# Conditional residual kernel: the load of W as two halves of 64 partitions on two queues

## The chip, the cores and the metric

The kernel runs on one core of a Trainium2 chip. The metric is the device time of one execution in microseconds (us); lower is better. Everything is float32 except the masks and indices, which are int32.

## The reference, cut to what matters

```python
# x (32, 32, 512), W (512, 512), b (512,), coeff (32,), mask (32, 512, 512) int32, weights (16, 32, 32)
def L0(x, W, b, coeff, mask):
    output = einsum('bsi,oi->bso', x, W) + b
    sign = (2 * mask - 1).astype(float32)
    diff = einsum('bsi,bio->bso', x, sign)
    return output + diff * coeff[:, None, None]

def L1(x, weights, condition):
    return einsum('bct,bcd->bdt', x, weights[condition])

x = x + L0(x, W, b, condB_coeff, mask)
x = x + L1(x, weights, itok_B_0_15)
```

The masks are 32 matrices of 1 MB each and W is one more; x is 2 MB and the output 2 MB.

## The kernel before, in words

The kernel is written with explicit semaphores: each engine has a block of its own, and instructions on an engine run in the order written.

**Loads.** SyncE (SP) issues, one behind the other, W (`w_in`, 1 MB, 128 partitions of 8 KB, L144), the two halves of x (`x_in`, L146), masks 0 and 1 as one transfer (L148), then a mask each (L153). There are 8 mask slots (`raw`); from mask 8 on SP waits for `acc_done` of the batch that held the slot. The last mask comes in three pieces (L157). Behind them SP issues the stores of `y`, a group of four batches each (L161), and the last group in two parts (L163, L165). ScalarE (ACT) issues four small loads on its own queue: `cond_row`, the coefficients into `row`, `bias_row` (L211 to L213), and, after GpSimd has cleared its tile, the condition weights `cw` (L215).

**Preparation.** GpSimd (POOL) builds an identity `ident` and `ones_w`, an identity that is added to W transposed (L184, L186), then clears `cw` (L189). TensorE (PE) waits for `ones_w_ready` and `w_landed`, transposes W with 16 matmuls (L307), waits for `row_ready` of VectorE (DVE; it needs all three small loads) and broadcasts the coefficients (L312), and transposes the halves of x (L316). DVE makes the one-hot rows, the coefficients and `wT` (L256, L258, L263). PE then broadcasts the bias (L335) and picks each batch's condition weights (L339).

**Main loop.** Four batches are a group, eight groups in all. Per batch DVE turns the mask into coefficient-scaled signs (`sgn`, L270), PE accumulates x times `wT` (L347) and x times `sgn` (L352) into `acc`, ACT copies `acc` to `x1` (L231), and PE multiplies `x1` by the batch's condition weights (L357). DVE finishes a group with the bias (L274), and SP stores it.

The W tile is the first part of `x1`, and `x_in` is the last part of `sgn`. The lines around the change that the printed functions don't explain by themselves:

```python
w_in = x1[:, 0:T, :]
w_v = W.rearrange("(p q) i -> p q i", q=T)
```

Of the kernel before, what the change touches and what calls it, by code (L numbers as in the profile page):

```python
# [11 lines left out]
P = 128  # L12


def cond_resid_kernel(
# [35 lines left out]
    w_v = W.rearrange("(p q) i -> p q i", q=T)  # L51
    cw_v = weights.rearrange("n c d -> n (c d)")

    with ExitStack() as ctx:
# [6 lines left out]
        def sem(name):  # L61
            return ctx.enter_context(nc.semaphore(name))
# [8 lines left out]
        w_in = x1[:, 0:T, :]  # L71
# [31 lines left out]
        w_landed = sem("w_landed")  # L103
# [37 lines left out]

        @block.sync
        def _(sp):
            sp.dma_start(w_in, w_v).then_inc(w_landed, 16)  # L144
            for n in range(2):
                sp.dma_start(x_in[:, n, :], x_v[n, :, :]).then_inc(x_landed[n], 16)  # L146

            sp.dma_start(raw[:, 0:2, :], mask_v[0:2, :, :].rearrange("b p e -> p b e")).then_inc(mask_landed[0], 16)  # L148
            for b in range(2, B - 1):
                if b >= SLOTS:  # L150

                    sp.wait_ge(acc_done, b - SLOTS + 1)
                sp.dma_start(raw[:, b % SLOTS, :], mask_v[b, :, :]).then_inc(mask_landed[b % SLOTS], 16)  # L153
            sp.wait_ge(acc_done, B - SLOTS)
            for n, (t0, t1) in enumerate(PIECES):
                lo, hi = D * t0, D * t1
                sp.dma_start(raw[:, SLOTS - 1, lo:hi], mask_v[B - 1, :, lo:hi]).then_inc(piece_landed[n], 16)  # L157

            for g in range(LAST):
                sp.wait_ge(y_ready, g + 1)  # L160
                sp.dma_start(out_v[g, :, :], y[:, g, :]).then_inc(stored, 16)  # L161
            sp.wait_ge(y_ready, G)
            sp.dma_start(out_v[LAST, 0:P - S, :], y[0:P - S, LAST, :]).then_inc(last_stored, 16)  # L163
            sp.wait_ge(y_ready, G + 1)
            sp.dma_start(out_v[LAST, P - S:P, :], y[P - S:P, LAST, :]).then_inc(last_stored, 16)  # L165
            sp.wait_ge(stored, 16 * LAST)
            sp.wait_ge(last_stored, 32)
# [40 lines left out]

        @block.scalar
        def _(act):  # L210
            act.dma_start(cond_row[:, :], cond.unsqueeze(0)).then_inc(small_landed, 16)  # L211
            act.dma_start(row[:, B:2 * B], coeff.unsqueeze(0)).then_inc(small_landed, 16)
            act.dma_start(bias_row[:, :], bias.unsqueeze(0)).then_inc(small_landed, 16)  # L213
            act.wait_ge(cw_zero, 1)
            act.dma_start(cw[0:P:GAP, :], cw_v).then_inc(cw_landed, 16)  # L215

            def copy_x(n, t, banks):
                act.wait_ge(xtr_done, T * n + t + 2)
                nc.scalar.activation(xT[:, t:t + 2, D * n:D * n + D], banks, ACT.Copy).then_inc(xT_act, 1)  # L219

            copy_x(0, 0, mix[:, :, :])
            copy_x(0, 2, gat[:, :, :])
            copy_x(1, 0, acc[:, 0:2, :])
            copy_x(1, 2, acc[:, 2:T, :])
            act.wait_ge(bias_done, 1)
            nc.scalar.activation(bias_all[:, :], gat[:, 0, :], ACT.Copy).then_inc(bias_ready, 1)

            def evacuate(b):

                act.wait_ge(acc_done, b + 1)  # L230
                return nc.scalar.activation(x1[:, b % SLOTS, :], acc[:, b % BG, :], ACT.Copy)  # L231

            for b in range(B - 3):
                evacuate(b).then_inc(x1_ready, 1)
            evacuate(B - 3)
            act.wait_ge(piece_landed[1], 16)
            nc.scalar.activation(sgn[:, SLOTS - 1, 2 * D:3 * D], raw[:, SLOTS - 1, 2 * D:3 * D], ACT.Identity,
                                 bias=minus_c[:, B - 1:B], scale=twice_c[:, B - 1:B]).then_inc(x1_ready, 1)
            evacuate(B - 2).then_inc(x1_ready, 1)
            act.wait_ge(acc_done, B)  # L240
            for lo, done, count in [(0, x1_ready, 1), (D // 2, staged, BG // 2)]:
                nc.scalar.activation(x1[:, SLOTS - 1, lo:lo + D // 2], acc[:, BG - 1, lo:lo + D // 2], ACT.Copy)\
                    .then_inc(done, count)
# [57 lines left out]
        def _(pe):  # L301

            pe.wait_ge(ones_w_ready, 1)
            pe.wait_ge(w_landed, 16)
            for t in range(T):
                for q in range(T):
                    last = nc.tensor.transpose(acc[:, t, :].rearrange("p (a q) -> p q a", q=T)[:, q, :],  # L307
# [104 lines left out]
```

## Time and profile before

| | |
|---|---|
| median of 3 runs | 99.05 us (98.79 to 99.28) |
| the profiled execution's own time | 99.34 us |
| its span | 97.0 us |
| granted TensorE clock | 0.995 of full |
| busy share of the span | PE 89%, DVE 56%, ACT 27%, POOL 25% |
| DMA | 38.88 MB, 401 GB/s over the span |

The span runs from the first to the last recorded instruction of the profiled execution; its own time is 2.34 us longer, and lies 0.29 us above the median of the unprofiled runs. Times in the rows are counted from the span's start. A wait is the idle time of an engine ahead of an instruction, with what ended it. A DMA's time to landing is counted from its issue.

### The profile page before, as it was taken

What the parts mean: (1) busy time and instruction counts of PE and PEld (TensorE: products, weight loads), DVE (VectorE), ACT (ScalarE), POOL (GpSimd) and SP (SyncE); (2) the same over time, 40 slices, a digit from 0 to 9 for tenths busy, and PEclk for the clock granted to TensorE, in tenths of its full rate; (3) what the DMA queues carried; (4) which work ended last, traced back from release to release, by engine and by line L of the source; (5) the groups of instructions that cost most, each with busy time, mean ns of one, the idle gap of its engine ahead of it and who ended that gap; (6) DMA issues with size and microseconds to landing.
All of it is one profiled execution on the core that took longest, in us unless ns stands there. A gap on an engine that the chain in (4) does not pass through costs nothing.

```text
span 97.0 us, 1596 instructions
## 1 busy us (share of the span) xinstructions
PE 86.6 (89%) x664; PEld 34.5 (36%) x664; DVE 54.6 (56%) x49; ACT 25.9 (27%) x40; POOL 24.7 (25%) x31
## 2 busy tenths in 40 slices
PE   0059979999999999999999999999999997999970
PEld 0058965123334324432523253333313531433120
DVE  0010734998209951994495567558556755586441
ACT  0005169004042222223122404042222222222520
POOL 6980030008305600830091038005100600000000
PEclk9999999999999999999999999999999999999998
DMA  2999999999999999999999999999999999999994
GB/s 27 385 420 419 426 412 422 422 429 422 419 419 422 426 422 426 415 419 426 422 429 409 422 426 426 426 412 419 426 429 422 419 412 426 429 412 391 403 380 113
DMA packets 6520, 38.88 MB, mean 401 GB/s; under 512 B 742, under 2 KB 742, under 8 KB 2167
## 3 DMA queue, kind: packets, MB, share of 16 engines
q1 hardware_dynamic: 6480, 38.80, 97.4%
q10 hardware_dynamic: 38, 0.07, 0.2%
q14 instruction: 2, 0.01, 0.0%
HBM read 36.77 MB, written 2.10 MB: 401 GB/s over the span
## 4 chain that ended last, share of the span: by engine, by line
PE 68%; DMA 16%; DVE 6%; POOL 5%; issue 1%; ACT 1%; POOLq 0%
PE acc L347 24%; PE acc L352 23%; DMA raw<-in_mask_Bx4096x_ik_dram 16%; PE mix L357 9%; PE acc L307 4%; PE mix L339 4%; DVE wT L263 2%; PE acc L316 2%; POOL y L186 2%; PE gat L373 2%; POOL y L184 2%; DVE y L274 2%; DVE sgn L270 1%; PE gat L335 1%; PE gat L312 1%
## 5 line engine op out<-in xcount | busy, mean ns | idle before, releaser
L270 DVE TENSOR_SCALAR sgn<-raw,coeffs 128x2048 f32<-128x2048 int32 (+2 forms) x33 | 43.4, 1341 | 14.0 <-DMA raw<-in_mask_Bx4096x_ik_dram 13.8
L347 PE MATMUL acc<-wT,x_now 128*32 128x512 f32 x256 | 38.8, 598 | 0.0
L352 PE MATMUL acc<-sgn,x_now 128*32 128x512 f32 x256 | 37.5, 594 | 0.8 <-ACT x L231 0.7
L231 ACT ACTIVATE x<-acc 128x512 f32<-128x512 f32 x31 | 18.5, 598 | 54.6 <-PE acc L352 54.6
L203 POOL COPY x_now<-xT 128x512 f32<-128x512 f32 x8 | 10.8, 1349 | 39.0 <-DVE y L274 37.7
L352 PEld LDWEIGHTS acc<-sgn,x_now 128*32 128x32 f32 x256 | 9.9, 109 | 19.2 <-issue 12.7
L274 DVE SCALAR_TENSOR_TENSOR y<-bias_all,gat,mix 128x512 f32<-128x512 f32 (+2 forms) x9 | 6.8, 754 | 16.3 <-PE mix L357 16.2
L357 PE MATMUL mix<-x,w_now 128*32 128x512 f32 (+1 forms) x80 | 15.2, 514 | 0.0
L347 PEld LDWEIGHTS acc<-wT,x_now 128*32 128x32 f32 x256 | 9.3, 109 | 11.3 <-issue 9.1
L206 POOL COPY w_now<-w 128x128 f32<-128x128 f32 x8 | 8.1, 1018 | 7.8 <-DVE w L284 7.8
L307 PE MATMUL acc<-ident,x 128*128 128x128 f32 x16 | 3.7, 421 | 6.0 <-POOL y L186 6.0
L357 PEld LDWEIGHTS mix<-x,w_now 128*32 128x32 f32 x80 | 4.4, 108 | 12.5 <-ACT x L231 9.9
L307 PEld LDWEIGHTS acc<-ident,x 128*128 128x128 f32 x16 | 3.3, 224 | 6.0 <-POOL y L186 6.0
L373 PEld LDWEIGHTS gat<-ones,w_now 32*128 32x128 f32 x16 | 2.3, 182 | 6.7 <-POOL x_now L203 3.4
L249 DVE TENSOR_SCALAR wrap<-cond_row 1x32 f32<-1x32 int32 x1 | 0.3, 279 | 6.6 <-DMA bias_row<-in_L_cond_b_dram 6.6
L339 PE MATMUL mix<-x,onehot 128*128 128x512 f32 x4 | 3.7, 1055 | 0.0
L219 ACT ACT_TABLE_LOAD x1 | 1.3, 1283 | 7.4 <-POOL x L189 7.4
L373 PE MATMUL gat<-ones,w_now 32*128 32x1 f32 x16 | 3.0, 256 | 0.0
L316 PE MATMUL acc<-ident,sgn 128*128 128x128 f32 x16 | 2.2, 289 | 0.6 <-DVE wT L263 0.6
L263 DVE TENSOR_TENSOR wT<-acc,y 128x1024 f32<-128x1024 f32 x2 | 2.3, 1214 | 0.0
L316 PEld LDWEIGHTS acc<-ident,sgn 128*128 128x128 f32 x16 | 2.0, 211 | 0.8 <-issue 0.8
L219 ACT ACTIVATE xT<-acc 128x1024 f32<-128x1024 f32 x2 | 2.0, 1025 | 0.8 <-PE acc L316 0.8
(32 smaller groups left out, 21.6 us busy)
## 6 DMA issues: line engine op xcount, KB each, us to landing
raw<-in_mask_Bx4096x_ik_dram SPq DMA_DIRECT2D x29, 1024.0 KB, 14.9
sgn<-in_x_dram SPq DMA_DIRECT2D x2, 1024.0 KB, 8.1
raw<-in_mask_Bx4096x_ik_dram SPq DMA_DIRECT2D x1, 2048.0 KB, 13.9
out_dram<-y SPq DMA_DIRECT2D x7, 256.0 KB, 15.4
x<-in_L_cond_W_dram SPq DMA_DIRECT2D x1, 1024.0 KB, 5.0
raw<-in_mask_Bx4096x_ik_dram SPq DMA_DIRECT2D x1, 512.0 KB, 16.1
raw<-in_mask_Bx4096x_ik_dram SPq DMA_DIRECT2D x2, 256.0 KB, 16.4
out_dram<-y SPq DMA_DIRECT2D x1, 192.0 KB, 2.1
```

Of the source, the lines that this page charges most:

```text
L203: nc.gpsimd.tensor_copy(x_now[:, g % 2, :, :], xT[:, :, P * g:P * g + P]).then_inc(staged, BG // 2)
L206: nc.gpsimd.tensor_copy(w2_now[:, g % 2, :].rearrange("p (b d) -> p b d", b=BG), w2[:, BG * g:BG * g + BG, :]).then_inc(staged, BG // 2)
L231: return nc.scalar.activation(x1[:, b % SLOTS, :], acc[:, b % BG, :], ACT.Copy)
L270: return nc.vector.tensor_scalar(sgn[:, b % SLOTS, lo:hi], raw[:, b % SLOTS, lo:hi], twice_c[:, b:b + 1], minus_c[:, b:b + 1], ALU.mult, A ...
L274: nc.vector.scalar_tensor_tensor(y[p0:p1, g, :], bias_all[p0:p1, :], gat[p0:p1, g % 2, 0:1], mix[p0:p1, g % 2, :], ALU.mult, ALU.add).then ...
L307: last = nc.tensor.transpose(acc[:, t, :].rearrange("p (a q) -> p q a", q=T)[:, q, :], w_in[:, q, :].rearrange("p (a t) -> p t a", t=T)[:, ...
L316: last = nc.tensor.transpose(bank.rearrange("p (i r) -> p r i", r=T)[:, r, :], x_in[:, n, D * r:D * r + D].rearrange("p (a t) -> p t a", t ...
L339: last = nc.tensor.matmul(mix[:, n, :], onehot[:, :, :].rearrange("n t b -> n (t b)"), cw.rearrange("n (c d) -> n d c", c=C)[:, n * NCOND: ...
L347: nc.tensor.matmul(acc[S * t:S * t + S, j, :], x_now[:, g, t, S * j:S * j + S], wT[:, t, :], start=True, stop=False)
L352: last = nc.tensor.matmul(acc[S * t:S * t + S, j, :], x_now[:, g, t, S * j:S * j + S], sgn[:, BG * g + j, D * t:D * t + D], start=False, s ...
L357: return nc.tensor.matmul(mix[S * j:S * j + S, g, lo:hi], w2_now[:, g, C * j:C * j + C], x1[:, BG * g + j, lo:hi], start=True, stop=True)
L373: nc.tensor.matmul(gat[:, g, 0:1], w2_now[0:C, g, :], ones[0:C, 0:1], start=True, stop=True)
```

## The change

W's transfer of 128 partitions on SP's queue is replaced by two transfers of 64 partitions, the lower on SP's queue and the upper on ACT's, each the first that its queue issues. Both raise `w_landed` by 16, and PE waits for 32.

```diff
@@ @block.sync
-            sp.dma_start(w_in, w_v).then_inc(w_landed, 16)
+            sp.dma_start(w_in[0:P // 2, :, :], w_v[0:P // 2, :, :]).then_inc(w_landed, 16)
             for n in range(2):
                 sp.dma_start(x_in[:, n, :], x_v[n, :, :]).then_inc(x_landed[n], 16)
@@ @block.scalar
         def _(act):
+            act.dma_start(w_in[P // 2:P, :, :], w_v[P // 2:P, :, :]).then_inc(w_landed, 16)
             act.dma_start(cond_row[:, :], cond.unsqueeze(0)).then_inc(small_landed, 16)
@@ @block.tensor
             pe.wait_ge(ones_w_ready, 1)
-            pe.wait_ge(w_landed, 16)
+            pe.wait_ge(w_landed, 32)
```

## Rows read from the trace of the kernel before

**Rows 1.** Stretches: length; busy us of each engine; PEclk, DMA share, GB/s.
```profile
2.00:5.98 3.98, 0.00 (x0) 0.00 (x1) 0.00 (x0) 0.00 (x0) 3.83 (x5) 1.00 0.84 344
5.98:20.00 14.02, 13.39 (x59) 8.99 (x59) 7.06 (x9) 5.86 (x6) 1.80 (x3) 1.00 1.02 424
54.80:70.70 15.90, 15.90 (x136) 5.97 (x134) 9.62 (x8) 4.18 (x7) 4.67 (x4) 1.00 1.01 421
70.70:94.11 23.41, 22.48 (x186) 7.51 (x175) 14.14 (x13) 6.86 (x12) 1.83 (x2) 1.00 1.02 415
```

**Rows 2.** DVE by time, late: start us, us, instruction, idle before it.
```profile
78.17 1.35 DVE L270 TENSOR_SCALAR sgn<-raw,coeffs 128x2048 f32<-128x2048 int32 x1 [1.10 <-DMA raw<-in_mask_Bx4096x_ik_dram]
80.66 1.35 DVE L270 TENSOR_SCALAR sgn<-raw,coeffs 128x2048 f32<-128x2048 int32 x1 [1.14 <-DMA raw<-in_mask_Bx4096x_ik_dram]
83.14 1.35 DVE L270 TENSOR_SCALAR sgn<-raw,coeffs 128x2048 f32<-128x2048 int32 x1 [1.14 <-DMA raw<-in_mask_Bx4096x_ik_dram]
...
90.71 0.55 DVE L270 TENSOR_SCALAR sgn<-raw,coeffs 128x512 f32<-128x512 int32 x1 [0.49 <-DMA raw<-in_mask_Bx4096x_ik_dram]
```

**Rows 3.** Timeline of all engines, late, PE's rows.
```profile
71.00 1.04 PE L352 MATMUL acc<-sgn,x_now 128*32 128x512 f32 x8
72.20 1.07 PE L352 MATMUL acc<-sgn,x_now 128*32 128x512 f32 x8 [0.16 <-DVE sgn L270]
80.44 1.04 PE L352 MATMUL acc<-sgn,x_now 128*32 128x512 f32 x8
82.15 1.06 PE L352 MATMUL acc<-sgn,x_now 128*32 128x512 f32 x8 [0.67 <-ACT x L231]
90.39 2.08 PE L352 MATMUL acc<-sgn,x_now 128*32 128x512 f32 x16
```

**Rows 4.** PE by time, the start and the first groups.
```profile
5.98 3.69 PE L307 MATMUL acc<-ident,x 128*128 128x128 f32 x16 [5.98 <-POOL y L186]
9.60 0.68 PE L312 MATMUL gat<-row,ones 1*128 1x64 f32 x2
...
21.72 1.04 PE L347 MATMUL acc<-wT,x_now 128*32 128x512 f32 x8
22.58 1.04 PE L352 MATMUL acc<-sgn,x_now 128*32 128x512 f32 x8
...
25.60 1.90 PE L352 MATMUL acc<-sgn,x_now 128*32 128x512 f32 x16
```

**Rows 5.** POOL by time, the start.
```profile
4.01 1.91 POOL L186 TENSOR_SCALAR_AFFINE_SELECT y<-y 128x2048 f32<-128x2048 f32 x1
```

**Rows 6.** DVE by time, the start.
```profile
6.57 0.28 DVE L249 TENSOR_SCALAR wrap<-cond_row 1x32 f32<-1x32 int32 x1 [6.57 <-DMA bias_row<-in_L_cond_b_dram]
6.88 0.18 DVE L252 SCALAR_TENSOR_TENSOR row<-cond_row,wrap 1x32 f32<-1x32 int32 x1
```

**Rows 7.** SP's queue by time: start us, us, line, transfer, count.
```profile
0.73 0.40 SPq L144 DMA_DIRECT2D x<-in_L_cond_W_dram  x1
1.19 0.89 SPq L146 DMA_DIRECT2D sgn<-in_x_dram  x2
```

**Rows 8.** ACT's queue by time, in the same columns.
```profile
0.73 0.52 ACTq L211 DMA_DIRECT2D cond_row<-in_itok_B_dram  x1
1.28 0.21 ACTq L212 DMA_DIRECT2D row<-in_condB_coeff_dram  x1
1.52 0.26 ACTq L213 DMA_DIRECT2D bias_row<-in_L_cond_b_dram  x1
6.85 0.55 ACTq L215 DMA_DIRECT2D x<-in_L_cond_weights_dram  x1
```

**Rows 9.** Time to landing: W's line, then the two halves of x.
```profile
DMA to landing us min/median/max: 5.0/5.0/5.0
...
DMA to landing us min/median/max: 7.0/8.1/9.1
```

**Rows 10.** Time to landing of the 29 single masks (L153).
```profile
DMA to landing us min/median/max: 11.4/14.9/25.3
```

**Rows 11.** DMA packets that start at 1.7 to 1.85, then 2.4 to 2.8 us.
```profile
q1 hardware_dynamic: 8, 0.07, 391.7%
...
q1 hardware_dynamic: 8, 0.07, 42.5%
```

**Rows 12.** ACT's queue (q10) packets: 1.6 to 1.7, 4.9 to 5.4, 5.7 to 6.3 us.
```profile
q10 hardware_dynamic: 2, 0.00, 1.2%
...
q10 hardware_dynamic: 2, 0.00, 0.3%
...
q10 hardware_dynamic: 2, 0.00, 1.0%
```

## The prediction

> **What bounds the kernel now.** I read the stretches first. From 5.98 us to the end of PE's work at 94.11 the 16 DMA engines are busy all the time (share 1.01 to 1.02, 415 to 424 GB/s), and PE is busy nearly all the time too [rows 1]. Two engines at full share can't both be what sets the end, so the waits must decide. In the late part DVE starts a mask's conversion at 78.17, 80.66 and 83.14 us, each time after 1.1 us of idle that the mask's landing ends [rows 2]. The distance is 2.485 us per 1 MB. That is the pace of the transfers: 128 descriptors of 8 KB on 16 DMA engines are 8 packets per engine, so 0.31 us per packet.
>
> PE's rows say whether it keeps up. Blocks of 8 matmuls follow each other every 0.86 us (21.72 to 22.58) [rows 4], although each is listed as longer. The block at 72.20 comes 1.20 us after the one at 71.00, so PE stood 0.34 us; the one at 82.15 comes 1.71 us after 80.44, so it stood 0.85 us. The view puts the second stall down to ACT, but the conversion from 80.66 ended at 82.01, and PE went on at 82.15 [rows 2, 3]: it is again a late mask. The last 16 take 2.08 us against 1.90 in an early group, 0.18 more [rows 3, 4]; there the last piece of the last mask is converted from 90.71 to 91.26. So PE has 0.34 + 0.85 + 0.18 = 1.37 us in hand over the transfers. The end is set by the DMA stream: its start, its bytes, its pace, and then a tail behind the last piece. I also asked whether a late PE would hold the stream back, since a mask is issued only when its slot is free. The shortest time from issue to landing of a mask is 11.4 us [rows 10], against 2.5 us of its own packets and roughly 1 us of latency, so some 7 us of work stand before each in the queues. An issue that is 1 or 2 us late changes no landing.
>
> **What the change removes and adds.** Step 1, bytes. The same 1 MB goes to the same 128 partitions in packets of 8 KB. If each half uses all 16 engines, an engine has 4 + 4 packets instead of 8: no change to its 2.5 us. One more completion write per engine is added; the bound from above is one small packet each, far below 0.1 us. I take 0.
>
> Step 2, SP's queue. W's issue (0.40 us) becomes one of half the descriptors; the two halves of x follow at 1.19 [rows 7]. If it gets shorter, x's descriptors arrive up to 0.2 us earlier. They queue behind W's packets anyway (x lands 7.0 and 9.1 us after issue [rows 9]), so this is worth 0 to the stream.
>
> Step 3, ACT's queue. A first issue on it takes 0.40 to 0.52 us, and the three small loads (0.52, 0.21, 0.26) move back by about 0.5 us, to end near 2.3 instead of 1.78 [rows 7, 8]. The next thing on ACT is the load of the condition weights at 6.85, which waits for POOL, so 4.5 us of idle cover the issues. Behind the issues stands the queue itself: the small loads' packets now have 4 packets of W ahead of them. Of the six packets of the small loads, two moved at 1.6 to 1.7 us, before W, two at 4.9 to 5.4 and two at 5.7 to 6.3 [rows 12], so bias landed at about 6.5 and DVE started at 6.57 [rows 6]. Now all six come behind W, interleaved with x: by the row's spacing (four packets in about 1 us) I put them one x packet (0.31 us) apart, at 5.2 to 7.1, and DVE's start at about 7.6 instead of 6.57. Its two instructions take 0.49 us to 7.06 now, to 8.1 then. PE asks for them at 9.60, behind W's 16 transposes [rows 4]: hidden, with 1.5 us to spare, and 1.37 us more behind that.
>
> Step 4, W's landing. W is issued at 0.73 and lands 5.0 us later, at 5.7 [rows 7, 9]. PE starts at 5.98, released by POOL's L186, which ends at 5.92 [rows 4, 5]. An earlier W is therefore worth nothing to PE. A later one has 0.2 us before PE notices and 1.37 us more before the end does: the time moves only if W lands after about 7.3. On ACT's queue the upper half is issued at the same 0.73, up to 0.12 us slower than on SP's (0.52 against 0.40); x's descriptors come at 1.19 plus the same latency. If the rings take turns, the upper half ends after W's eight packets and one or two of x: 0.3 to 0.6 us late, 6.0 to 6.3. PE then starts 0 to 0.4 us late. I take 0.3, and 0 at the end, since the 1.37 us cover it.
>
> Step 5, the start of the stream, the one term that reaches the end undiminished. No packet of W starts before 1.7 us. Eight start at 1.7 to 1.85, occupying 3.917 x 0.15 x 16 = 9.4 engine-us, 1.18 us each; the other eight start at 2.4 to 2.8 and take 0.425 x 0.4 x 16 = 2.7 engine-us, 0.34 each [rows 11]. So both groups finish their first packet at much the same moment, near 2.9 us. Either data simply doesn't arrive earlier after an idle start, and the change does nothing; or the delays belong to writing 128 descriptors, and halves written in parallel bring data sooner. Bounds: 0 at one end; at the other all engines start at 1.75 and need 0.34 us, ready at 2.1, 0.8 us sooner. On the side of a loss, two queues that share the writing could start 0.1 to 0.2 us later: ACT's first issue took 0.12 us longer than SP's for one single descriptor. I take 0, because the long packets and the short ones end together, which looks like one common moment rather than a queue of writes.
>
> The sum: 0 + 0 + 0 + 0 + 0. The profiled execution keeps its 97.0 span and 99.34 us, and against the median, 0.29 us below it, that is 99.05. I say 99.0, as a possible gain of step 5 under 0.2 us is a little likelier than a loss. A change under 0.5% (0.5 us) is about what a measurement of this kernel can't tell from none.
>
> **The rivals.** (A) *The upper half waits behind x.* If an engine serves SP's ring for long before it looks at ACT's, x's first half goes first. For it speaks that the coefficient load, issued at 1.28, moved no packet until after 4.9 us, when W was through [rows 8, 12]. Against it, that it then went ahead of nearly all of x, although x was issued at 1.19, and that the upper half is issued together with the lower. Price: 8 packets, 2.5 us; W lands at 8.2 to 8.3, PE starts 2.3 us late, 1.37 are covered, and 0.9 us remain: 99.95. It decides only past 7.3.
> The Trainium skill, "DMA: Bandwidth & Descriptors", section "Queues, rings and completion order", says that an engine takes turns between rings by packets in its own sense, about 9 to 17 descriptors each, and drains one before it switches. By that rule SP's ring could give its four W packets and then half or all of x's eight before ACT's ring is seen, which is rival A's case and its 99.95. The four small packets that moved in two pairs half a microsecond apart, with x between them, speak against so coarse a turn.
>
> (B) *The stream starts earlier* by step 5's upper bound. All landings move 0.5 to 0.8 us forward, PE has 1.37 us of stalls to give up, so the end follows in full: 98.25 to 98.55, say 98.4. For it: eight engines got their first packet 0.7 us after the others. Against it: the common end of the first packets.
>
> (C) *The small loads become the bound.* If each needs a turn behind 8 packets of x (2.5 us each, from 5.2), bias moves at about 10.3 and lands at about 10.8, PE's L312 comes at 11.3 instead of 9.60, 1.7 us late; 1.37 are covered, 0.3 remain: 99.4, still no change by the bound. Behind masks 0 and 1 in one transfer (16 packets, 5 us) it would be another 2.5 us: 101.9. It decides once bias lands after 10.5.
>
> **How the numbers follow.** No change 0.74 (the forecast, C's mild form and small forms of A and B). A in full 0.10, C's heavy form 0.03, other losses such as a later start of the stream 0.02: slower 0.15. B 0.10, other 0.01: faster 0.11. Range: step 5's likely gain below gives 98.45, A's 99.95 above is cut a little, as less than 0.1 lies there: 98.45 to 99.8. The forecast's own range, from the spread of the three runs, is 98.7 to 99.4.
>
> **What would show it.** Right: DVE's late conversions still wait on masks and still come 2.485 us apart, at the same times within 0.2 us; PE's stalls at 72, 82 and 90 us sum to 1.37 minus PE's late start; PE starts at 6.0 to 6.4, now possibly released by W. A shows as PE's first wait ended by the W transfer near 8.2. B shows as first packets that end before 2.5 us and a conversion at 80.66 that starts at 80.2 or before. C shows as PE idle ahead of L312, with DVE's L249 after 9. The forecast is wrong if the first packets' common end is a matter of descriptors after all, or if ACT's ring is served in turns of a whole transfer.

## The result and the profile after

The changed kernel takes 101.08 us (median of 5 runs, 100.91 to 101.15) against 99.25 us before in the same session: a ratio of 1.0197, with a 95% interval of 1.017 to 1.0224. It is about 2 us slower, and the interval is well clear of no change. All ratios in this document compare executions in the chip's usual, faster state, and the few that fell into a slower one are left out. The forecast was 99.0 us, within 98.45 to 99.8, so it was wrong.

The stretches of the changed kernel, in the columns of [rows 1] (length; busy us of PE, PEld, DVE, ACT, POOL; PEclk, DMA share, GB/s):

```profile
2.00:5.98 3.98, 0.00 (x0) 0.00 (x0) 0.00 (x0) 0.00 (x0) 3.83 (x5) 1.00 1.04 239
5.98:20.00 14.02, 11.08 (x55) 8.58 (x56) 4.90 (x8) 5.87 (x6) 1.80 (x3) 1.00 1.00 391
54.80:70.70 15.90, 15.90 (x135) 5.50 (x127) 9.73 (x9) 4.18 (x7) 4.69 (x4) 1.00 1.02 425
70.70:94.11 23.41, 22.10 (x186) 7.65 (x186) 14.42 (x13) 6.67 (x11) 1.83 (x2) 1.00 1.01 415
```

Read the last two columns together. From 2 to 5.98 us the DMA engines are as busy as ever (1.04), yet they move 239 GB/s where they moved 344. Later they run at 425 and 415, against 421 and 415 before. Busy time alone would have hidden this: the share counts the whole time that a packet takes, however slowly its bytes move.

The packets say it more sharply. These are the rows of data packets that start at 3.0 to 3.8 us and at 4.8 to 5.8 us (queue: packets, MB, their time as a share of 16 engines):

```profile
q1 hardware_dynamic: 20, 0.16, 96.0%
...
q10 hardware_dynamic: 31, 0.25, 116.1%
```

In the first, SP's half: 0.96 x 0.8 x 16 / 20 = 0.61 us per packet. In the second, ACT's half: 1.161 x 1.0 x 16 / 31 = 0.60 us. Before, a packet of 8 KB took 0.31. In each of these stretches only one of the two queues has packets: but for a short overlap near 4 us, the halves were served one behind the other, each at half pace.

DVE's late conversions, in the columns of [rows 2]:

```profile
82.80 1.35 DVE L271 TENSOR_SCALAR sgn<-raw,coeffs 128x2048 f32<-128x2048 int32 x1 [1.14 <-DMA raw<-in_mask_Bx4096x_ik_dram]
85.29 1.35 DVE L271 TENSOR_SCALAR sgn<-raw,coeffs 128x2048 f32<-128x2048 int32 x1 [1.14 <-DMA raw<-in_mask_Bx4096x_ik_dram]
...
92.85 0.55 DVE L271 TENSOR_SCALAR sgn<-raw,coeffs 128x512 f32<-128x512 int32 x1 [0.48 <-DMA raw<-in_mask_Bx4096x_ik_dram]
```

The pace is unchanged, 2.49 us per mask, and every landing is 2.14 us later: 80.66 became 82.80, and 90.71 became 92.85. The span grew by as much, from 97.0 to 99.1. PE, in the columns of [rows 3] and [rows 4]:

```profile
8.13 3.44 PE L308 MATMUL acc<-ident,x 128*128 128x128 f32 x16 [8.13 <-DMA x<-in_L_cond_W_dram]
...
72.66 1.04 PE L353 MATMUL acc<-sgn,x_now 128*32 128x512 f32 x8
74.36 1.07 PE L353 MATMUL acc<-sgn,x_now 128*32 128x512 f32 x8 [0.65 <-DVE sgn L271]
...
82.59 1.04 PE L353 MATMUL acc<-sgn,x_now 128*32 128x512 f32 x8
84.30 1.06 PE L353 MATMUL acc<-sgn,x_now 128*32 128x512 f32 x8 [0.66 <-ACT x L232]
...
92.53 2.08 PE L353 MATMUL acc<-sgn,x_now 128*32 128x512 f32 x16
```

PE starts 2.15 us late, now released by W. The first block of the main loop, before and after, shows what is left of that:

```profile
19.98 1.07 PE L347 MATMUL acc<-wT,x_now 128*32 128x512 f32 x8
```

```profile
21.62 1.06 PE L348 MATMUL acc<-wT,x_now 128*32 128x512 f32 x8
```

It comes 1.64 us late, as the preparation ahead of it took 13.49 us in this execution against 14.00. The stream is 2.14 us late, 0.50 more. So PE now stands longer than before: 1.70 - 0.86 = 0.84 us (0.34 before), 1.71 - 0.86 = 0.85 us, and again 0.18 us in the last 16 matmuls, 1.87 us instead of 1.37. At the end it waits for masks, as before, and what made the kernel longer is the late stream and not PE's late start. The chain of waits lists 7.26 us of the W transfer at its head, but W delayed both PE's start and the stream behind it, by nearly the same time, and the chain names only the first. DVE's first small instruction and the loads behind W, in the columns of [rows 6] and [rows 9], SP's half of W first and then x:

```profile
10.11 0.17 DVE L250 TENSOR_SCALAR wrap<-cond_row 1x32 f32<-1x32 int32 x1 [10.11 <-DMA bias_row<-in_L_cond_b_dram]
```

```profile
DMA to landing us min/median/max: 7.3/7.3/7.3
...
DMA to landing us min/median/max: 9.1/10.2/11.3
```

W was complete at 0.73 + 7.3 = 8.0 us instead of 5.7. This view gives the 7.3 to SP's half and 4.9 to ACT's, but both halves raise the same semaphore; by the packets above it was ACT's half that came second.

### The profile page after: what moved, and what is told of

It reads as the page before. It is cut to its first block, busy times and chain, and to the rows that moved or that the text cites. A ratio compares the mean times of both kernels' runs of the same rounds, so it can differ in the third digit from the quotient of the medians.

```text
span 99.1 us, 1597 instructions
## 1 busy us (share of the span) xinstructions
PE 85.9 (87%) x664; PEld 33.9 (34%) x664; DVE 54.1 (55%) x49; ACT 25.9 (26%) x40; POOL 23.7 (24%) x31
## 4 chain that ended last, share of the span: by engine, by line
PE 66%; DMA 24%; DVE 6%; issue 1%; ACT 1%
PE acc L348 23%; PE acc L353 22%; DMA raw<-in_mask_Bx4096x_ik_dram 17%; PE mix L358 8%; DMA x<-in_L_cond_W_dram 7%; PE mix L340 4%; PE acc L308 3%; DVE wT L264 2%; PE acc L317 2%; PE gat L374 2%; DVE y L275 2%; DVE sgn L271 1%; PE gat L336 1%; ACT x L232 1%; PE gat L313 0%
## 5 line engine op out<-in xcount | busy, mean ns | idle before, releaser
L206 POOL COPY w_now<-w 128x128 f32<-128x128 f32 x8 | 7.2, 895 | 8.1 <-DVE w L285 8.1
```

The lines of the kernel that those rows point to most:

```text
L206: nc.gpsimd.tensor_copy(w2_now[:, g % 2, :].rearrange("p (b d) -> p b d", b=BG), w2[:, BG * g:BG * g + BG, :]).then_inc(staged, BG // 2)
```

## The experiments

Ratios are to the kernel before, run on the same chip. Because the stream sets the end, one number of each profile says how late it is: the start of the conversion of the last mask piece, 90.71 us in [rows 2]. It is taken from one execution, and the ratio from the median of several, so the two need not agree to the last tenth.

| run | ratio (95% interval) | last piece converted from |
|---|---|---|
| the change | 1.0197 (1.017 to 1.0224) | 92.85 |
| e1, halves, both on SP | 1.0207 (1.0169 to 1.0245) | 93.00 |
| e2, two queues, columns | 1.0001 (0.9979 to 1.0023) | 90.70 |
| e3, middle half and two quarters of W | 1.0228 (1.0183 to 1.0273) | 92.70 |
| e4, two masks in halves | 1.0539 (1.0491 to 1.0587) | 95.67 |
| e7, W whole on ACT's queue | 1.0173 (1.0152 to 1.0194) | - |
| e8, seven stores in halves | 0.9997 (0.9978 to 1.0016) | 90.89 |
| e9, two masks, middle half and quarters | 1.0239 (1.0213 to 1.0264) | 93.65 |
| e10, one mask in strips of 16 | 1.045 (1.0429 to 1.0472) | 95.06 |
| e11, small loads later | 1.0023 (0.9995 to 1.0052) | 90.69 |
| e12, halves, middle rows read | 1.0492 (1.0445 to 1.054) | 95.72 |
| e13, middle half, lower rows read | 1.0231 (1.0183 to 1.0279) | 93.26 |
| e14, two masks in strips of 32 | 1.0514 (1.0458 to 1.0571) | 96.00 |

Two theories stood at first: the halves are slow because of which partitions they cover, or because two queues have packets at once. **e1** keeps the halves and takes away the second queue; **e2** keeps the queues and lets each transfer cover all partitions.

```diff
# e1, against before; PE waits for 32
-            sp.dma_start(w_in, w_v).then_inc(w_landed, 16)
+            for p in range(0, P, 64):
+                sp.dma_start(w_in[p:p + 64, :, :], w_v[p:p + 64, :, :]).then_inc(w_landed, 16)
# e2, against before; PE waits for 32
-            sp.dma_start(w_in, w_v).then_inc(w_landed, 16)
+            sp.dma_start(w_in[:, 0:T // 2, :], w_v[:, 0:T // 2, :]).then_inc(w_landed, 16)
...
+            act.dma_start(w_in[:, T // 2:T, :], w_v[:, T // 2:T, :]).then_inc(w_landed, 16)
```

> Two halves of 64 partitions, both on SP's queue; ACT's queue as before. Partitions theory (a transfer that covers only partitions 0 to 63, or only 64 to 127, moves at half the pace, 0.6 us per 8 KB packet, on whichever queue): the stream loses 2.5 us less whatever the start gives back, so about 2 us slower than before, as the changed kernel. Two-queues theory (the loss comes from packets on both queues at once): 0.31 us per packet and no change, within 0.3 us of before.

> W still as two transfers of 512 KB on the two queues, but each covers all 128 partitions (4 KB of each). Partitions theory: full pace, so no change, within 0.4 us of before (either sign, by the start of the stream). Two-queues theory: half pace while W moves, about 2 us slower, as the changed kernel.

e1 lost as much as the change, with nothing of W on ACT's queue; e2 lost nothing. The stretch 4.5 to 6.5 us of e1, then the packets of each queue and the stretch 3 to 5 us of e2:

```profile
4.50:6.50 2.00, 0.00 (x0) 0.00 (x0) 0.81 (x2) 0.00 (x0) 2.00 (x2) 1.00 0.98 217
```

```profile
q10 hardware_dynamic: 114, 0.45, 54.9%
q1 hardware_dynamic: 103, 0.40, 48.9%
```

```profile
3.00:5.00 2.00, 0.00 (x0) 0.00 (x0) 0.00 (x0) 0.00 (x0) 1.85 (x2) 1.00 1.04 426
```

e1 moves 217 GB/s on one queue; e2 has both queues at work at once, 0.45 and 0.40 MB, and moves 426. The two-queues theory falls.

**e3 and e4** ask what about the partitions matters, and whether the place in the stream does.

```diff
# e3, against before; PE waits for 48
+            sp.dma_start(w_in[32:96, :, :], w_v[32:96, :, :]).then_inc(w_landed, 16)
+            sp.dma_start(w_in[0:32, :, :], w_v[0:32, :, :]).then_inc(w_landed, 16)
+            sp.dma_start(w_in[96:128, :, :], w_v[96:128, :, :]).then_inc(w_landed, 16)
# e4, against before; DVE's waits on that slot raised to match
-                sp.dma_start(raw[:, b % SLOTS, :], mask_v[b, :, :]).then_inc(mask_landed[b % SLOTS], 16)
+                for p, n in ([(0, P // 2), (P // 2, P // 2)] if b in (12, 20) else [(0, P)]):
+                    sp.dma_start(raw[p:p + n, b % SLOTS, :], mask_v[b, p:p + n, :])\
+                        .then_inc(mask_landed[b % SLOTS], 16)
```

> All on SP's queue: partitions 32 to 95 as one transfer, then 0 to 31, then 96 to 127. Partitions theory in its form that a transfer is slow when it stays on one side of partition 64: the middle half moves at full pace (0.31 us per packet), the two quarters at half pace (4 packets of 0.62 instead of 0.31 per engine), so the stream loses 1.2 us and the kernel is 0.9 to 1.3 us slower. Size theory (any transfer of under 128 partitions is slow, whatever partitions it covers): the middle half takes 0.6 us per packet too, and the loss is 2 us or more. Two-queues theory: no change.

> W whole as before; masks 12 and 20, in the middle of the stream, each as two transfers of 64 partitions on SP's queue. Partitions theory: 8 packets at 0.62 instead of 0.31 us per engine, 2.5 us per mask, so 4.6 to 5.0 us slower, about 104.0; the step is seen twice in DVE's waits. Theory that the loss belongs to the cold start or to W: no change.

e4 came as the partitions theory said: the stream is 95.67 - 90.71 = 4.96 us late, 2.48 us per halved mask, and the time 5.4% longer, a little over the forecast's 5.0 us. The stretch 41 to 44 us, inside mask 12:

```profile
41.00:44.00 3.00, 3.00 (x30) 1.10 (x30) 1.66 (x2) 0.60 (x1) 0.56 (x1) 1.00 1.02 221
```

That is the pace of e1's halves. Neither W nor the start of the stream is needed. e3 missed the sum of every theory in part. Its stretches 3 to 4 us (the middle half) and 4.5 to 6.5 us (the quarters):

```profile
3.00:4.00 1.00, 0.00 (x0) 0.00 (x0) 0.00 (x0) 0.00 (x0) 0.86 (x1) 1.00 0.95 393
4.50:6.50 2.00, 0.00 (x0) 0.00 (x0) 0.85 (x2) 0.00 (x0) 2.00 (x2) 1.00 0.98 217
```

The middle half moves at nearly full pace and the quarters at half, as forecast, but the stream is 1.99 us late, not 1.2. The start of the stream explains little of the difference: from 1.5 to 3.0 us the kernel before moves 148 GB/s and e3 115, which is (148 - 115) x 1.5 = 50 KB, or 0.12 us at 424 GB/s, and e2 moves 115 there too and loses nothing. More is lost behind the quarters: from 6.9 to 8.0 us e3 moves 357 GB/s where the kernel before moves 454, another 107 KB or 0.25 us. The remaining 0.4 to 0.5 us stays open.

**e9** therefore repeats e3's cut in the middle of the stream, and **e10** and **e14** cut finer. The loop is e4's, with these lists of first partition and count.

```diff
# e9
+                for p, n in ([(32, 64), (0, 32), (96, 32)] if b in (12, 20) else [(0, P)]):
# e10
+                for p, n in ([(p, 16) for p in range(0, P, 16)] if b in (12,) else [(0, P)]):
# e14
+                for p, n in ([(p, 32) for p in range(0, P, 32)] if b in (12, 20) else [(0, P)]):
```

> Masks 12 and 20 each as partitions 32 to 95, then 0 to 31, then 96 to 127, on SP's queue. One-side theory (slow when all the partitions of a transfer lie on one side of partition 64): 4 of 8 packets per engine at 0.6 us instead of 0.31, 1.2 us per mask, so 2.4 us slower; at most 3.5 if the 16 engines drift apart, as they did for W. Size theory (slow when under 128 partitions): all 8 packets slow, 5 us slower, as with two halves.

> Mask 12 alone as eight transfers of 16 partitions, one packet per engine each. Theory that few partitions share few ways into the memory, and that 16 neighbours reach a quarter of them: 1.24 us per packet, 7.4 us slower, less (down to 5) if engines run ahead into the next strip. Theory of two sides only: 0.6 us per packet as with halves, 2.5 us slower. Theory of a fixed cost per extra transfer, put at the 2.5 us that one split of a mask costs: seven more transfers, 17 us slower.

> Masks 12 and 20 as four transfers of 32 partitions each. One-side theory: 32 neighbours are no worse than 64 of one side, 0.6 us per packet, 5 us slower, as with two halves (a little more or less if engines run ahead across strips). Theory that the number of partitions counts: 1.2 us per packet, up to 15 us slower. Theory of a fixed cost per extra transfer: three times that of the halves, 15 us.

Stretches of e9 (middle half, then quarters), e14 and e10:

```profile
40.00:41.00 1.00, 1.00 (x16) 0.36 (x8) 1.00 (x2) 0.39 (x1) 1.00 (x2) 1.00 1.06 442
42.00:44.00 2.00, 2.00 (x24) 0.64 (x20) 0.89 (x1) 0.11 (x1) 0.00 (x0) 1.00 0.99 217
```

```profile
41.00:44.00 3.00, 3.00 (x30) 1.10 (x30) 1.84 (x2) 0.60 (x1) 0.68 (x1) 1.00 1.02 219
```

```profile
41.00:46.00 5.00, 5.00 (x47) 1.67 (x43) 3.27 (x3) 1.27 (x3) 2.16 (x2) 1.00 1.03 161
```

e9 moves 442 GB/s beside the middle half and 217 in the quarters; the time is 2.4% longer, as the one-side theory said. The stream is 2.94 us late, within its 3.5, in a profiled execution whose span of 100.0 us is the longest of e9's four; the others have 99.2 to 99.6. The size theory, 5 us, falls: 64 partitions are fast if they lie on both sides of partition 64. e14 shows that 32 neighbours are no slower than 64 (219 GB/s, 5.1%), and that the number of transfers isn't what costs: four per mask cost what two do. e10 is slower per packet, 161 GB/s, which is 16 x 8192 bytes / 161 GB/s = 0.81 us for one packet, but not the 1.24 us of the quarter theory; the stream is 4.35 us late, under the forecast's lower end of 5. The theory of two sides only, with its 2.5 us, falls too: 16 neighbours are slower than 32. Packets of neighbouring strips could share the ways in; that wasn't separated.

**e12 and e13** split where a transfer writes from what it reads; rows of two masks then stand in the wrong places, while bytes and work stay the same.

```diff
# e12: destination, source, count
+                for p, s, n in ([(0, 32, 64), (64, 32, 64)] if b in (12, 20) else [(0, 0, P)]):
+                    sp.dma_start(raw[p:p + n, b % SLOTS, :], mask_v[b, s:s + n, :])\
# e13
+                for p, s, n in ([(32, 0, 64), (0, 64, 32), (96, 96, 32)] if b in (12, 20) else [(0, 0, P)]):
```

> Masks 12 and 20 as two transfers to partitions 0 to 63 and 64 to 127, both reading rows 32 to 95 of the mask (so two of the 32 masks hold wrong halves; the work and the bytes are the same). If the slow side is where the transfer writes, as before with two halves: packets of 0.6 us, 5 us slower. If it is which stretch of the main memory it reads: the middle rows are read at full pace, no change.

> The converse for masks 12 and 20: partitions 32 to 95 filled from rows 0 to 63, 0 to 31 from rows 64 to 95, 96 to 127 from rows 96 to 127 (rows of two masks stand in the wrong places). If writing decides: as with the same cut and rows in place, half the packets slow, 2.4 us slower. If reading decides: all packets slow, 5 us slower.

e12 writes one side and reads the middle rows: 4.9% longer, 5.01 us late, as with plain halves (e4). e13 writes the middle and reads the lower rows: 2.3%, 2.55 us late, as e9 and not the 5 us of a reading rule. So the destination partitions decide, not the stretch of main memory. e12 in the stretch 41 to 44 us:

```profile
41.00:44.00 3.00, 3.00 (x29) 0.98 (x28) 2.00 (x2) 0.60 (x1) 0.90 (x1) 1.00 1.03 224
```

**e8** asks the same of stores.

```diff
# the two waits for `stored` are doubled to match
-                sp.dma_start(out_v[g, :, :], y[:, g, :]).then_inc(stored, 16)
+                for p in (0, P // 2):
+                    sp.dma_start(out_v[g, p:p + P // 2, :], y[p:p + P // 2, g, :]).then_inc(stored, 16)
```

> Loads as before; the seven stores of 256 KB each as two of 64 partitions on SP's queue. If one side is slow for reading the on-chip memory too: a store takes 1.3 instead of 0.65 us, the seven 4.5 us more, and as they stand right ahead of the last store, which is issued 0.6 us before they end, the kernel is 4 to 4.5 us slower. If only loads are slow: no change.

No change. The stretch 91 to 94 us, all stores: 

```profile
91.00:94.00 3.00, 3.00 (x26) 0.80 (x18) 0.89 (x2) 1.34 (x4) 0.00 (x0) 1.00 1.06 401
```

It moves 401 GB/s; the kernel before moves 406 there. Stores differ from the loads in direction and in packet size (2 KB), and which of the two spares them wasn't tried.

**e7** makes PE late and leaves the stream alone.

```diff
-            sp.dma_start(w_in, w_v).then_inc(w_landed, 16)
...
+            act.dma_start(w_in, w_v).then_inc(w_landed, 16)
             act.dma_start(cond_row[:, :], cond.unsqueeze(0)).then_inc(small_landed, 16)
```

> W as one transfer of 128 partitions on ACT's queue, x first on SP's. Partitions theory: both queues run at full pace, 0.31 us per packet, so the stream and DVE's late waits stay; W shares the engines with x and lands up to 2.5 us later than 5.7, PE starts up to 2.3 us late, of which 1.37 us are covered: 0 to 0.9 us slower. Two-queues theory: packets of 0.6 us while both have work, 2 us or more slower.

Both queues work at nearly full pace together (406 GB/s from 3 to 8 us, against 422 before), so the two-queues theory falls once more. But whole transfers on two queues share the engines, W lands late, and the kernel is 1.7% slower by another way: PE.

```profile
8.74 3.66 PE L307 MATMUL acc<-ident,x 128*128 128x128 f32 x16 [8.74 <-DMA x<-in_L_cond_W_dram]
```

```profile
79.14 4.15 DVE L270 TENSOR_SCALAR sgn<-raw,coeffs 128x2048 f32<-128x2048 int32 x3
83.52 1.35 DVE L270 TENSOR_SCALAR sgn<-raw,coeffs 128x2048 f32<-128x2048 int32 x1 [0.23 <-DMA raw<-in_mask_Bx4096x_ik_dram]
```

PE starts 2.76 us late, and DVE now converts three masks in a row without a wait: PE has become the bound. With 1.37 us in hand that gives 1.39 us; the ratio says 1.7, which is above the 0.9 expected because W came 0.5 us later than rival A had it. The remaining 0.3 us is open. The late rows of this profile show more delay than that, because in it TensorE's granted clock was 0.68 from 20 to 24 us, part of that time at the lower of its two levels (1.2 of 2.4 GHz), after PE had worked since 15.94 without a stop. The block at 22.71 took 1.71 us instead of the usual 0.86 or 0.89, and PE's delay against before grew from 2.73 us to 3.78. So that PE bounds the usual executions too rests on the sum, 2.76 against 1.37, and on the ratio.

**e11** delays ACT's small loads, to see whether two issues at once hold up the start.

```diff
+            act.wait_ge(ones_w_zero, 1)
             act.dma_start(cond_row[:, :], cond.unsqueeze(0)).then_inc(small_landed, 16)
```

> ACT's three small loads wait until GpSimd's first clear of y is through (about 3.8 us), so SP's first issue is alone. If two issues at once hold each other up at the start, W's first packets start up to 0.2 us earlier and so does the whole stream: up to 0.2 us faster. Otherwise no change; the small loads land near 8 us, ahead of the 9.2 us from which PE would notice.

The last piece is converted from 90.69 us against 90.71, and the ratio is 1.0023: nothing to gain. The small loads did land later than forecast, and PE noticed. Its wait, and DVE's last instructions:

```profile
10.46 0.43 PE L313 MATMUL gat<-row,ones 1*128 1x64 f32 x2 [1.17 <-DVE row L253]
...
93.51 1.55 DVE L275 SCALAR_TENSOR_TENSOR y<-bias_all,gat,mix 96x512 f32<-96x512 f32 x2 [2.27 <-PE mix L358]
```

PE stood 1.17 us there, and DVE's last instructions come at 93.51 us against 93.36, only 0.15 late: that is the 1.37 us in hand at work. The span of this execution is nevertheless 98.2 us instead of 97.0, because its last store took 2.7 us to land instead of 1.6. Four of e11's twelve executions took 99.97 to 100.19 us, while none of the seventeen of the kernel before, beside them, took more than 99.27. Whether the change causes this slow last store, and how, stays open. No experiment points to a version that is faster than before.

## Why the prediction was wrong

**What bounds the kernel: right.** The DMA stream set the end, and delays of it reached the end undiminished (e4). PE had about 1.4 us in hand: a wait of 1.17 us was nearly absorbed (e11), a start 2.76 us late was not (e7). The amount varies between executions, as the preparation took 14.00 us before and 13.49 in the change's.

**Step 1, bytes: this is the step that failed.** It said that a half which uses all 16 engines leaves the 2.5 us of W as they are. All 16 engines were busy, but a packet took 0.60 to 0.61 us instead of 0.31. Eight of them make 4.8 us instead of 2.5, some 2.4 us more; 2.14 us reached the landings. The start of the stream gave back about 0.15 us of it (191 GB/s against 148 from 1.5 to 3.0 us is 65 KB). The step asked how many engines carry a transfer and never how many partitions take it in, and the range had no bound for it. The rows before couldn't show it: all large loads there cover 128 partitions.

The Trainium skill, "SBUF — State Buffer", section "Door 1: The DMA port swizzle", states that the 128 partitions are reached through 16 ports, and that partitions 0 to 63 use only eight of them and 64 to 127 the other eight, with 32 neighbours reaching as many as 64. By that rule a half moves at half pace, a middle half at full pace and strips of 32 like halves; e1, e9 and e14 agree (217, 442 and 219 GB/s). For 16 neighbours it gives a quarter of the pace, an estimate of 0.31 x 4 = 1.24 us per packet; e10 measured 0.81, with the strips one right behind the other. The stores of e8 did not follow the rule: 401 GB/s in halves against 406. The Trainium skill, "DMA: Bandwidth & Descriptors", section "Rules for kernel authors", advises against two transfers to disjoint partition halves, because both use the same engines and go one behind the other. The trace agrees with the order, which costs nothing by itself, as the bytes are the same; the 2% measured here is the half pace.

**Step 2, SP's queue: no effect, as forecast, but the other way round.** The issue of half of W took 0.55 us instead of 0.40, not less, and x was issued at 1.33 instead of 1.19. x came late because of W, not because of its issue.

**Step 3, small loads: too small, and hidden.** The issues on ACT's queue ended at 2.84 us, not near 2.3. DVE started at 10.11 us, not at 7.6. PE, itself late, asked for the row at 11.49, so nothing stood. Had PE been on time it would have lost about 0.9 us, within its 1.37.

**Step 4, W's landing.** Forecast 6.0 to 6.3 us, measured 8.0: the half pace again. The forecast sign that PE's late stalls would shrink by its late start failed as well; they grew from 1.37 to 1.87 us, because the masks came later still. The turn between queues was not the issue: the lower half went, then the upper, then x, so rival A's mechanism did not occur although its PE start, 8.2, nearly matches the 8.13. What tells them apart is that in A the late masks come on time, and here they came 2.14 us late.

**Step 5, the stream's start: right in the main.** No packet starts before 2.0 us, where eight had started at 1.7 to 1.85. The packets of the change that start between 2.0 and 2.5 us:

```profile
q1 hardware_dynamic: 16, 0.13, 128.8%
```

That is 1.288 x 0.5 x 16 / 16 = 0.64 us each, so the first come through at about 2.6 us or later, little ahead of the 2.9 before; no gain of B's size appeared. e11 adds that simultaneous issues aren't the reason.

**Rivals.** A, B and C all missed. The loss had no rival of its own, and "slower" had 0.15 of the chance for other reasons.

## What to carry to other kernels

Judge a load by the partitions it writes, not only by its bytes, engines and queue: keep every large load across both sides of partition 64, and if it must be cut, cut it along the columns (e2, no loss) rather than by partitions. When a DMA share stays full, look at GB/s beside it and work out the time of a packet; that separates a stream that is longer from one that is slower. When two delays of about the same size appear, here PE's start and the stream, look at the waits near the end: the engine that still waits there is not the one that sets the time.

## What the runs showed of the hardware that was not expected

- Loads whose destination lies in partitions 0 to 63 or 64 to 127 alone moved 217 to 224 GB/s, where loads to all partitions moved 415 to 426, with all DMA engines shown as busy (e1, e4, e9, e12, e14). A load to partitions 32 to 95 moved 393 to 442 (e3, e9).
- The price hardly depends on the queue, on the place in the stream or on the rows read: 2.14 us for W at the start on two queues, 2.29 on one (e1), 2.48 us per 1 MB mask in halves (e4), 2.5 with the middle rows read (e12).
- Stores of 64 partitions kept their pace (401 against 406 GB/s, e8).
- Two queues whose transfers cover all partitions ran together at 426 GB/s (e2), and at 406 GB/s with W's landing delayed by 2.9 us (e7).
